# Ternary feed-forward weights made on GpSimd alone, in two operations a piece, during the cross-attention

## The diff under test

Pieces now go through five slots (before, seven places in all). GpSimd does every piece in two operations: it multiplies by the inverse scale, takes the minimum with 1 and writes 32-bit integers over the piece, then takes the maximum with -1 and writes bf16 into w_q. VectorE and ScalarE no longer touch these pieces. The low part of weight piece 23 goes from GpSimd to VectorE, in head 7. All 16 pieces stand in GpSimd's order ahead of the addition of the bias bo to x1. Core of the diff:

```diff
-F_SLOT = [n % FSLOTS for n in range(4 * NF - 5)] + [FSLOTS, FSLOTS + 1, FSLOTS + 2, FSLOTS + 3, 0]
-F_HOME = (SLOTS - 2, SLOTS - 1, 0, 1)
+F_SLOT = [n % FSLOTS for n in range(2 * NF)] + [(1, 2, 0, 3, 4)[i % 5] for i in range(2 * NF)]
+F_HOME = (SLOTS - 2, SLOTS - 1)
...
-Q_ORDER = (0, 1, 2, 3, 4, 5, 6, 7, 11, 12, 8, 9, 13, 14, 10, 15)
-Q_ON_POOL = Q_ORDER[7:]
-LO_ON_POOL = (3, 5, 9, 11, 13, 15, 17, 19, 21, 23)
+LO_ON_POOL = (3, 5, 9, 11, 13, 15, 17, 19, 21)
...
             def f_quant(i):
-                piece, n = f_piece(2 * NF + i), 2 * NF + i
-                pool.wait_ge(wf_scale, 3 * (i // NF) + 3)
+                n, k = 2 * NF + i, i // NF
+                pool.wait_ge(wf_scale, 3 * k + 3)
                 pool.wait_ge(f_in[F_SLOT[n]], 16 * (F_ROUND[n] + 1))
-                pool.tensor_scalar(piece, piece, wq_inv[:, i // NF:i // NF + 1], MAGIC, ALU.mult, ALU.add).then_inc(wf_round_pool, 1)
+                whole = f_piece(n).bitcast(I32)
+                pool.tensor_scalar(whole, f_piece(n), wq_inv[:, k:k + 1], 1.0, ALU.mult, ALU.min).then_inc(wf_round, 1)
+                pool.wait_ge(wf_round, i + 1)
+                pool.tensor_scalar(w_q[:, i, :], whole, -1.0, None, ALU.max).then_inc(wf_q, 1)
 
             pool.wait_ge(b_q_full, 2)
             pool.memset(raw(b1_row), 0.0).then_inc(b1_zero, 1)
-            w_split_lo(23)
-            for i in Q_ON_POOL[:3]:
+            for i in range(2 * NF):
                 f_quant(i)
...
-            f_quant(Q_ON_POOL[3])
-            f_quant(Q_ON_POOL[4])
...
-            for i in Q_ON_POOL[5:]:
-                f_quant(i)
...
-            def f_sign(i):
-                act.wait_ge(*rounded(i))
-                act.activation(w_q[:, i, :], f_piece(2 * NF + i), ACT.Sign, bias=magic[:, 1:2]).then_inc(wf_q, 1)
...
-                if h < 5:
-                    f_sign(h)
-                elif h < 7:
+                if h in (5, 6):
                     w_split_hi(h + 17)
-                else:
-                    f_sign(5)
...
-                if h < 6:
-                    f_quant(h)
-                elif h == 6:
-                    w_split_lo(22)
-                elif h == 7:
-                    f_quant(6)
+                if h >= 6:
+                    w_split_lo(h + 16)
```

More of the change, by code:

```diff
@@ L15 @@
 BF16 = mybir.dt.bfloat16
+I32 = mybir.dt.int32
 ALU = mybir.AluOpType
@@ L221, in build @@
             "g_done", "g_hi_done", "g_lo_done", "y_full", "x1_done"))
-        (f_abs, wf_tot, wf_scale, wf_round, wf_q, wf_round_pool) = (sem(n) for n in (
-            "f_abs", "wf_tot", "wf_scale", "wf_round", "wf_q", "wf_round_pool"))
+        (f_abs, wf_tot, wf_scale, wf_q, wf_round) = (sem(n) for n in (
+            "f_abs", "wf_tot", "wf_scale", "wf_q", "wf_round"))
         (bo_in, b_stats, b_var, b_eps, b_rstd, b_xn, b_xbias, b_xt_full, b_xt_hi, b_xt_lo, b_q_full, b_q_hi, b_q_lo) = (sem(n) for n in (
@@ L284, in quantised @@
         def quantised(i):
-            return wf_q, Q_ORDER.index(i) + 1
+            return wf_q, i + 1
         def h_rounded(t, n):
@@ L304, in h_turned @@
             return P[:, HT_BANK[t][n], 0:CH * TT].rearrange("p (j t) -> p j t", j=CH)
-        def rounded(i):
-            return (wf_round_pool, Q_ON_POOL.index(i) + 1) if i in Q_ON_POOL else (wf_round, i + 1)
         def view(tile, n):
@@ L385, in load_ffn @@
             def load_ffn(n):
-                if F_SLOT[n] >= FSLOTS + 2:
-                    sp.wait_ge(sc_full, 2 * H)
-                elif F_SLOT[n] >= FSLOTS:
+                if F_BEFORE[n] is None:
                     sp.wait_ge(b_q_full, 2)
@@ L407, in _ @@
                 load_piece(n)
-            for i in (3, 4, 5, 6, 7, 11, 12):
+            for i in (3, 4):
                 load_ffn(2 * NF + i)
@@ L413, in _ @@
                 sp.dma_start(raw(b1_row[row:row + 1, :]), raw(b1_s[:, part, :])).then_inc(b1_row_in, 16)
+            for i in range(5, 2 * NF):
+                load_ffn(2 * NF + i)
             sp.wait_ge(sc_full, 2 * H)
@@ L419, in _ @@
             sp.dma_start(b2_b[:, :], b2.rearrange("(a n) -> a n", a=1).broadcast_to([TT, D])).then_inc(f_bias, 16)
-            for i in (8, 9, 13, 14, 10, 15):
-                load_ffn(2 * NF + i)
             for t in range(NT):
@@ L523, in _ @@
                 pool.tensor_tensor(cs[:, t, 18:19], cs[:, t, 16:17], mhalf[:TT, 0:1], ALU.pow).then_inc(f_rstd[t], 1)
-            pool.wait_ge(f_vec[1], 8)
-            for i in Q_ON_POOL[5:]:
-                f_quant(i)
             pool.wait_ge(f_bias, 16)
@@ L677, in _ @@
             q_split(1)
-            f_sign(0)
             exp(0, 0)
@@ L701, in _ @@
                 act.activation(r_b[:, :, t * TT:(t + 1) * TT], P[:, t, 0:KC * TT].rearrange("p (c t) -> p c t", c=KC), ACT.Copy).then_inc(r_done, 1)
-            f_sign(6)
             for n, (a, b) in enumerate(ON_CUTS):
@@ L707, in _ @@
                 act.activation(on_hi[:, a:b, :], o_f[:, a:b, :], ACT.Copy).then_inc(on_hi_done, 1)
-            for i in Q_ORDER[7:12]:
-                f_sign(i)
             table(ACT.Gelu)
@@ L747, in _ @@
             r_row(1)
-            f_sign(Q_ORDER[12])
             gelu(0, 3)
-            f_sign(Q_ORDER[13])
             gelu(1, 0)
             gelu(1, 1)
-            f_sign(Q_ORDER[14])
             gelu(1, 2)
             gelu(1, 3)
-            f_sign(Q_ORDER[15])
             h_quant(0, 2)
@@ L953, in f_mean @@
                 dve.reciprocal(wq_inv[:, k:k + 1], w_mean[:, k:k + 1]).then_inc(wf_scale, 1)
[L955 to L959, removed]
             f_mean(0)
@@ L973, in _ @@
             q_split(0)
-            f_quant(0)
             q_split(1)
```

## What the kernel has to compute

```python
def weight_quant(w):
    scale = 1.0 / jnp.clip(jnp.mean(jnp.abs(w)), EPS, None)
    wq = jnp.clip(jnp.round(w * scale), -1.0, 1.0)
    return (wq, scale)

def qlinear(x, w, b):
    xq, sx = act_quant(x)
    wq, sw = weight_quant(w)
    y = jnp.einsum('bsd,hd->bsh', xq, wq) / (sx * sw)
    return y + b

h = layernorm(x, gamma, beta)
h = qlinear(h, w1, b1)
h = jax.nn.gelu(h, approximate=False)
out = qlinear(h, w2, b2)
```

## Baseline

| | busy us | share of the span |
|---|---|---|
| TensorE matmul | 180.4 | 88% |
| VectorE | 144.7 | 71% |
| ScalarE | 133.2 | 65% |
| GpSimd | 71.5 | 35% |

### One profiled run, no edit

How to read it: one execution, slowest core, us unless ns; L and a number is a source line. 1 busy time by engine, 2 the same in 40 slices (tenths; PEclk the granted TensorE clock), 3 DMA queues, 4 the chain that set the end, 5 groups by cost and what they waited for, 6 DMA issues and landing times.

```text
span 204.7 us, 3088 instructions; the slowest of 8 cores (199.6 to 204.7 us)
## 1 busy us (share of the span) xinstructions
PE 180.4 (88%) x1108; PEld 149.9 (73%) x1109; DVE 144.7 (71%) x274; ACT 133.2 (65%) x231; POOL 71.5 (35%) x70
## 2 busy tenths in 40 slices
PE   7879999988889999995981998899998789988993
PEld 7769999756789888763760997799997665455661
DVE  1478699689581687877355159799999887676961
ACT  3354950555966366768457547999987869449730
POOL 1830593456042052450157020000006754229410
PEclk9978999999969999999999589999999999999999
DMA  6999399998976612034796686143250759300002
GB/s 141 234 327 349 129 238 294 247 257 293 328 277 205 205 8 98 0 90 145 223 283 203 230 271 203 42 149 118 99 220 0 172 144 361 120 0 0 0 2 91
DMA packets 11919, 34.76 MB, mean 170 GB/s; under 512 B 1784, under 2 KB 3584, under 8 KB 11904
## 3 DMA queue, kind: packets, MB, share of 16 engines
q1 hardware_dynamic: 11152, 31.95, 51.2%
q10 hardware_dynamic: 752, 2.62, 4.2%
HBM read 34.08 MB, written 0.47 MB: 169 GB/s over the span
## 4 chain that ended last, share of the span: by engine, by line
PE 35%; DVE 18%; ACT 8%; issue 6%; POOL 6%; DMA 6%; SPq 1%; ACTq 0%; POOLq 0%; DVEq 0%
PE psum L68 8%; PE psum L69 7%; PE psum L70 7%; DMA f_raw<-in_w_ffn 6%; PE psum L1314 4%; DVE small L935 3%; PE psum L1406 3%; PE psum L1328 3%; DVE pt_lo L939 2%; ACT f_raw L608 2%; DVE w_lo L772 2%; PE psum L1399 2%; DVE qk_lo L791 1%; DVE qk_sin L806 1%; POOL small L482 1%
## 5 line engine op out<-in xcount | busy, mean ns | idle before, releaser
L454 POOL TENSOR_TENSOR w_lo<-w_raw,w_hi 128x1024 fp32r<-128x1024 f32 (+1 forms) x10 | 25.0, 2505 | 71.2 <-ACT w_hi L549 71.2
L549 ACT ACTIVATE w_hi<-w_raw 128x1024 fp32r<-128x1024 f32 (+2 forms) x24 | 24.3, 1018 | 5.9 <-DMA w_raw<-in_w_split 5.9
L772 DVE TENSOR_TENSOR w_lo<-w_raw,w_hi 128x1024 fp32r<-128x1024 f32 (+1 forms) x14 | 20.2, 1440 | 11.2 <-ACT w_hi L549 11.2
L68 PE MATMUL psum<-xt_hi,w_hi 128*128 128x224 f32 x64 | 18.7, 292 | 2.7 <-DVE v_lo L812 1.3
L608 ACT ACTIVATE f_raw<-f_raw 128x1024 f32<-128x1024 f32 x16 | 16.8, 1052 | 4.9 <-DMA f_raw<-in_w_ffn 4.9
L69 PE MATMUL psum<-xt_lo,w_hi 128*128 128x224 f32 x64 | 18.3, 286 | 0.0
L70 PE MATMUL psum<-xt_hi,w_lo 128*128 128x224 f32 x64 | 18.2, 285 | 0.0
L935 DVE TENSOR_REDUCE small<-psum 112x1 f32<-112x750 f32 x16 | 14.8, 933 | 2.1 <-PE psum L70 2.1
L656 ACT ACTIVATE prob<-psum,small 112x750 f32<-112x750 f32 x16 | 14.2, 887 | 3.1 <-DVE small L935 2.3
L1314 PE MATMUL psum<-idn,prob 112*125 112x112 f32 x96 | 13.5, 283 | 2.8 <-DVE pt_lo L939 1.9
L68 PEld LDWEIGHTS psum<-xt_hi,w_hi 128*128 128x128 f32 x64 | 13.0, 203 | 3.4 <-DVE v_lo L812 2.0
(11 more groups left out here) (198 smaller groups left out, 542.2 us busy)
## 6 DMA issues: line engine op xcount, KB each, us to landing
f_raw<-in_w_ffn SPq DMA_DIRECT2D x23, 512.0 KB, 5.0
w_raw<-in_w_split SPq DMA_DIRECT2D x21, 512.0 KB, 8.4
f_raw<-in_w_ffn ACTq DMA_DIRECT2D x5, 512.0 KB, 4.6
w_raw<-in_w_ffn SPq DMA_DIRECT2D x4, 512.0 KB, 5.9
tab<-in_xpos SPq DMA_DIRECT2D x2, 896.0 KB, 10.0
dmat<-pw_scr SPq DMA_DIRECT2D x1, 784.0 KB, 10.7
w_raw<-in_w_split SPq DMA_DIRECT2D x2, 384.0 KB, 6.1
ctx_raw<-in_ctx_t SPq DMA_DIRECT2D x3, 188.0 KB, 5.1
```

The costliest lines, as they stand in the source:

```text
L68: pe.matmul(out, l_hi, r_hi, start=start, stop=False)
L454: pool.tensor_tensor(flat(w_lo, n), flat(w_raw, n), raw(flat(w_hi, n)), ALU.subtract).then_inc(w_lo_pool, 1)
L549: act.activation(flat(w_hi, n), flat(w_raw, n), ACT.Copy).then_inc(w_hi_done, 1)
L772: dve.tensor_tensor(flat(w_lo, n), flat(w_raw, n), raw(flat(w_hi, n)), ALU.subtract).then_inc(w_lo_dve, 1)
```

## Timing with the edit

Change in run time: +28.9%.

The changed kernel takes 264.39 us (median of 4 runs, 263.18 to 266.16) against 205.15 us: a ratio of 1.289, 95% interval 1.282 to 1.296. It is slower by 59 us. The profiled execution took 263.2 us, with a span of 261.3 us on its slowest core.

A forecast was written before the change was run, and what follows sets the result against it. TensorE was taken to bound the heads up to the sixth and nearly fill the feed-forward part. Gains of 1.8, 0.2 and 0.7 us sum to 2.7 us off, 205.65 to 203.0 us, range 200.6 to 207.5.

The forecast's parts named there:

- the price of GpSimd's added work: GpSimd's 32 added operations, ahead of the bias: 2.4 us a piece, so 16 pieces from 123.2 end near 162.
- The prediction's rival: Integer conversion makes a GpSimd operation 1.7 us; bias 12 us late, about 213 us; slower by over 2%: chance 0.22.
- What bounds the early heads: Up to the sixth head TensorE's matmuls bound the kernel; VectorE roundings and ScalarE signs removed there give nothing.
- The gain: 2.7 us off: 1.8 in head 7, some 0.2 behind the heads, some 0.7 in the feed-forward part.
- The slack of 3 us for the bias: At the sum after the projection: bias additions end near 165, needed by some 168.5, leaving 3 us.

## Afterwards

### Why the prediction was wrong

The forecast was 203.0 us, with a range to 207.5; the kernel took 264.4 us.

**The step that failed is the price of GpSimd's added work.** It was put at 2.4 us a piece, from two multiply-and-add operations of the kernel before that took 2.22 us together. A piece took 6.6 us: 3.71 us for multiply-then-minimum, 2.77 us for the single maximum, and on average some 0.16 us for gaps and for operations slowed beside VectorE. Rows of one arithmetic form were used for two others. This is the main cause of the measured outcome: 16 pieces took 106.3 us on GpSimd, the bias that stands behind them in its queue came at about 227 us, and VectorE waited 63.3 us for it. With the minimum replaced by an addition and the maximum by a subtraction, both on fp32, the kernel took 225.8 us (16 times 2.59 us, 41 us, off GpSimd's queue). With the second operation made a multiply-then-add as well it took 203.7 us, which takes off another 16 times 1.73 us, 28 us, of which 6.5 us became spare time of the bias. The clip is left out in both.

The Trainium skill, "GPSIMD Engine Reference", section 4.1 "Engine selection", says that one-input elementwise work on GpSimd is roughly line-rate. The traces agree for the forms of multiply and add, 1.04 to 1.14 us for 1,024 elements a partition; for a minimum, a maximum, a subtract or a single step they show 2.8 to 3.7 us, and the measurement decides.

**The prediction's rival was right in its chain and wrong in its cause and size.** It had GpSimd end late and the bias hold the projection's sum, by conversion to integers at 1.7 us an operation, 213 us in all (its own 12 us of lateness on top of 203.0 would be 215). The chain is what happened. But writing integers cost nothing: multiply-then-add into 32-bit integers took 1.12 us, the same as into fp32, and with all integers gone but minimum and maximum kept the kernel stayed at 266.9 us. The range gave this side too little, since it held no price for a minimum or a maximum, of which the trace of before has no large operation on GpSimd.

**What bounds the early heads was right.** There TensorE bounds both kernels, and the signs and roundings that left VectorE and ScalarE gave nothing back: GpSimd ran its dear operations beside those heads without slowing them. Counted from GpSimd's memset of the bias row, the first row maximum of the last head begins at 33.1 us before and at 33.2 us in the changed kernel, on all cores within 0.1 us.

**The gain was read rightly, if a little small.** It was summed to 2.7 us: 2.0 in and behind the last heads, 0.7 in the feed-forward part. It can be seen where GpSimd's work is cheap, with multiply-then-add alone. On the eight cores of each trace, GpSimd's memset of the bias row to the sum behind the projection takes 48.2 us in the median (47.9 to 49.1) against 50.6 us before (48.9 to 51.5), 2.4 us less. Of this 0.4 us is there when the last transposes begin (37.7 us after the memset, 38.1 before) and 2.2 us when ScalarE copies the reciprocals that scale the outputs (41.6, before 43.8 in the median), so it lies in the last head, as forecast. From that sum to the end of the core's span it is 33.4 to 33.5 us against 34.4 to 34.6, 1.0 us less. TensorE's wait ahead of the last transposes went from 1.35 to 0.73 us, not to nothing: VectorE's low part in head 7 took 1.66 us beside GpSimd, where 1.23 us was assumed. In the changed kernel the gain in the last head is there and drowned by the wait: VectorE's last low part of the attention's output begins 45.9 to 46.0 us after the memset, before 48.7 us in the median (47.3 to 49.7).

**The slack of 3 us for the bias** was the right place to look, as the first thing that a late GpSimd hits. It was counted to the end of both additions, though the sum needs only the first. With cheap operations it is 6.5 us to the first and some 5 us to the end of the second.

### What to carry to other kernels

Price an operation on GpSimd from a row with the same arithmetic steps, not only the same shape and types; a form that no row of the kernel shows is an open price, and the range must carry it times its count. Before moving work onto one queue, multiply: 32 operations turn 2 us of error each into over 60 us, and whatever short operation stands behind them in order, here an addition of 1.2 us, carries the whole delay to the critical path. Where the mathematics allows it, write a step on this engine as multiply-then-add; a subtraction turned into one of these fell from 2.77 to 1.04 us here. The quick runs leave the clip out, so no run shows a kernel with the right weights at this price.

### What the runs showed of the hardware that was not expected

- On GpSimd an arithmetic step more can make an operation faster: a subtraction alone took 2.77 us, a multiply by 1 with an addition of the negative 1.04 us, both from fp32 to bf16 on 128 x 1024. Output in bf16, fp32 or 32-bit integers made no difference to multiply-then-add (1.12 us each, factor from a tile), and a factor from the instruction took 1.05 us where one from a tile took 1.12.
- GpSimd and VectorE slow each other only in some pairs. A GpSimd operation that began during VectorE's low part of a weight piece (two inputs in SBUF) took 4.44 us for 3.71, and in the run with multiply-then-add 1.89 for 1.04, where VectorE's own took 1.66 for 1.23. But a low part that ran wholly within one of GpSimd's multiply-then-minimum operations slowed neither:

```profile
145.67 3.71 POOL L496 TENSOR_SCALAR w_raw<-w_raw,wq_inv 128x1024 int32<-128x1024 f32 x1
```

```profile
147.00 1.23 DVE L745 TENSOR_TENSOR w_lo<-w_raw,w_hi 128x1024 fp32r<-128x1024 f32 x1
```

  Maxima and splits read from PSUM kept their 0.94 us and 1.68 us for three beside a GpSimd that was never idle. The Trainium skill, "SBUF — State Buffer", section "Who interferes with whom", states that a VectorE instruction with two SBUF inputs contends with a GpSimd instruction that reads SBUF and one with at most one such input, outside its two-port modes, does not. The traces agree on the second; on the first they agree for the operations that began during a low part, and the pair shown differs from it, where the measurement decides.
- TensorE came back from its long idle stretch at the low clock. In stretches of the changed kernel (busy us of each engine, PEclk the granted clock):

```profile
183.00:225.00 42.00, 0.06 (x1) 0.00 (x0) 0.00 (x0) 0.00 (x0) 41.42 (x14) 0.53 0.25 47
225.00:239.00 14.00, 4.93 (x15) 3.00 (x15) 9.89 (x23) 2.77 (x6) 8.68 (x9) 0.50 0.00 0
239.00:258.00 19.00, 18.76 (x101) 11.98 (x100) 11.81 (x29) 8.71 (x14) 2.89 (x3) 0.96 0.04 13
```

The granted clock is 0.50 (1.2 GHz) when the feed-forward part begins, after some 50 us in which TensorE did nothing, and the first four matmuls of its products took 1.96 us where they took 1.07 us before. Against the kernel before this part lost nothing in sum: the fillers were no longer ahead of the transposes of x, which began 6.4 us behind the sum (227.11 to 233.53) where before it was 8.6 us (170.29 to 178.88), and from there to the end of the span it took 27.8 us against 25.8. Against the run with multiply-then-add alone, which has the same work behind the sum and came to it without the idle stretch, it took some 0.7 us more (34.1 against 33.4 us in the median of the cores).
